# New written-out instruction orders on four engines, with projections half a group ahead of the keys

### What does this kernel compute?

```python
shift = silu(t) @ W_ada.T + b_ada
h = _ln(x, ln1_g, ln1_b) + shift
qkv = (h @ Wqkv.T).reshape(b, n, 3, H, HD)              # H 16, HD 64
q = _ln(qkv[:, :, 0].transpose(0, 2, 1, 3), qn_g, qn_b)
k = _ln(qkv[:, :, 1].transpose(0, 2, 1, 3), kn_g, kn_b)
v = qkv[:, :, 2].transpose(0, 2, 1, 3)
attn = softmax(einsum('bhnd,bhmd->bhnm', q, k) / sqrt(HD))
x = x + einsum('bhnm,bhmd->bhnd', attn, v).transpose(0, 2, 1, 3).reshape(b, n, H * HD) @ Wout.T
tok = x.reshape(-1, d)
gate = softmax(tok @ Wgate.T)
vals, idx = top_k(gate.T, bs // E)                      # E 8
idx_flat, w = idx.T.reshape(-1), vals.T
g = _ln(tok[idx_flat], mlp_g, mlp_b).reshape(k_cap, E, d)
y = gelu(einsum('ked,ehd->keh', g, fc1s) + b1s)
y = (einsum('keh,edh->ked', y, fc2s) + b2s) * w[..., None]
tok = tok.at[idx_flat].add(y.reshape(-1, d))
...
```

### Which lines change?

The loops over groups on TensorE, VectorE, ScalarE and GpSimd are replaced by straight lists of calls, in another order. Operations, tiles, buffers and transfers stay the same. Helpers are cut into smaller steps (the denominator and its reciprocal, the five steps of a gate probability, the copies of the own tokens' results), and each helper now holds the waits that its place in the loop had implied. On TensorE the first two projections of group g+1 come ahead of the scores of group g-1 (in the middle groups), and the head transposes of a group often stand next to each other. GpSimd clears the graph's tiles before the first statistics. The counts of the comparisons stand one by one between expert products, and the last three experts' second products come at the end.

```diff
+def own_free(i, j):
+    pe.wait_ge(t_copied, 4 * i)
+    pe.wait_ge(k_copied, i)
+    if j == 1 and i >= 2:
+        pe.wait_ge(at_copied, i - 1)
...
+def count_of(g):
+    if g == 0:
+        pe.wait_ge(gsub_done, 4)
+    pe.wait_ge(cmp_done, COMPARED.index(g) + 1)
+    last = count(cmp[:, g, :, :], first=(g == 0), last_one=(g == G - 1))
+    if g == G - 1:
+        last.then_inc(count_mm, 1)
...
 # TensorE
-for i in range(G):
-    g, g1, g2 = i, i - 1, i - 2
-    for r in range(4):
-        if g1 >= 0:
-            ...
-            heads_T(g1, r)
-            ...
-        if r == 0:
-            continue
-        queries_keys(g, r - 1)
-        ...
-    queries_keys(g, 3)
-    if g2 >= 0:
-        folded_values(g2)
-        weights_T(g2)
-    ...
-    if g1 >= 0:
-        ...
-        own_first(i)
-        scores(g1)
-        own_second(i)
-    if g2 >= 0:
-        logits(g2)
...
+scores(3)
+weights_T(2)
+shift_shares(4, 0)
+logits(2)
+shift_shares(4, 1)
+heads_T(4, 0)
+heads_T(4, 1)
+queries_keys(5, 2)
+queries_keys(5, 3)
+transpose_h(6)
+heads_T(4, 2)
+heads_T(4, 3)
+queries_keys(6, 0)
+queries_keys(6, 1)
+weights_T(3)
+own_probs(5, 0)
+scores(4)
...
+weights_T(5)
+own_output()
+logits(4)
+scores(6)
+heads_T(7, 0)
+folded_values(5)
+heads_T(7, 1)
+logits(5)
+heads_T(7, 2)
+heads_T(7, 3)
+own_transpose()
+folded_values(6)
+expert_first(0)
+expert_first(1)
+scores(7)
+expert_first(2)
+weights_T(6)
+expert_second(0)
+logits(6)
+expert_second(1)
+expert_first(3)
+expert_first(4)
+folded_values(7)
+weights_T(7)
+expert_second(2)
+expert_first(5)
+logits(7)
+expert_second(3)
+count_of(0)
+count_of(1)
+count_of(2)
+expert_second(4)
+count_of(3)
+count_of(4)
+expert_first(6)
+count_of(5)
+expert_first(7)
+count_of(6)
+count_of(7)
+expert_second(5)
+expert_second(6)
+expert_second(7)
...
 # VectorE, end of group 5 to the own tokens
+scale_heads(6, 3)
+denominator(5)
+square_sum(7, 0)
+copy_u4(4)
+one_over(5)
+square_sum(7, 1)
+affine_second(6, 2)
+compare(0)
+scale_heads(7, 0)
+square_sum(7, 2)
+square_sum(7, 3)
+own_tokens()
+scale_heads(7, 1)
+own_stats()
+scale_heads(7, 2)
+copy_u4(5)
+own_aggregate()
+scale_heads(7, 3)
+gate_max(1)
+gate_less(1)
+own_normalize()
...
 # ScalarE, from the last group on
+head_power(7, 3)
+affine(7, 0)
+affine(7, 1)
+gate_exp(1)
+affine(7, 2)
+affine(7, 3)
+exponent(6)
+gelu_table()
+hidden(0)
 hidden(1)
+copy_aT(6)
+exp_table()
 gate_exp(2)
+exponent(7)
+gelu_table()
 hidden(2)
 hidden(3)
+copy_aT(7)
 hidden(4)
+exp_table()
 gate_exp(3)
+gelu_table()
+hidden(5)
+hidden(6)
+hidden(7)
```

More of the change, by code:

```diff
@@ L427, in _ @@
                     PT(rstd2[:, :], vpe2[:, :], neghalf[:, 0:1], ALU.pow).then_inc(rstd2_done, 1)
+            clear_graph()
+            token_rstd(1)
+            token_rstd(2)
+            divide(0)
+            divide(1)
+            own_place(0)
+            shifts_scales()
+            divide(2)
+            own_place(1)
+            adjacency()
+            divide(3)
+            own_place(2)
+            small_sums()
+            gate_sums()
+            divide(4)
+            own_place(3)
+            ordered_table()
+            divide(5)
+            own_rstd()
+            divide(6)
             for k in range(4):
@@ new lines, in gelu_table, with exp_table, copy_folds, copy_gate_blocks @@
+            def gelu_table():
+                load_table(ACT.Gelu_apprx_tanh)
+            def exp_table():
+                load_table(ACT.Exp)
+            def copy_folds():
+                act.wait_ge(wu_mm, 1)
+                CP(w_u[:, :], WU).then_inc(wu_done, 1)
+                CP(ada_raw[:, :, :, :].rearrange("p k j b -> p (k j b)"), ADA).then_inc(wu_done, 1)
+            def copy_gate_blocks(par):
+                act.wait_ge(wg_mm, 1)
+                rs = slice(HD * par, HD * (par + 1))
+                CP(wg_blk[rs, :, par, :], own_bank(1, 1)[rs, 0:PAIRS * E].rearrange("p (r e) -> p r e", e=E)).then_inc(wg_done, 1)
@@ new lines, in copy_probs, with copy_oT @@
+            def copy_probs(j):
+                act.wait_ge(own_mm, j + 1)
+                CP(own_p[:, 4 * j:4 * j + 4, :], own_bank(5, j).rearrange("p (e t) -> p e t", e=4)).then_inc(own_copied, 1)
+            def copy_oT(j):
+                act.wait_ge(av_mm, j + 1)
+                CP(oT[:, 4 * j:4 * j + 4, :], own_bank(6, j).rearrange("p (r t) -> p r t", r=4)).then_inc(o_copied, 1)
+            square(0, 0)
+            centred(2)
+            head_log(0, 0)
+            head_power(0, 0)
@@ new lines, in _ @@
+            square(0, 1)
+            square(0, 2)
+            head_log(0, 1)
+            square(0, 3)
+            affine(0, 0)
+            head_power(0, 1)
+            head_log(0, 2)
+            head_power(0, 2)
+            head_log(0, 3)
+            head_power(0, 3)
+            square(1, 0)
+            affine(0, 1)
+            head_log(1, 0)
+            square(1, 1)
+            head_power(1, 0)
+            affine(0, 2)
+            square(1, 2)
+            square(1, 3)
+            head_log(1, 1)
@@ new lines, in _ @@
+            head_log(1, 2)
+            head_power(1, 1)
+            head_power(1, 2)
+            affine(0, 3)
+            copy_gate_blocks(0)
+            head_log(1, 3)
+            head_power(1, 3)
+            copy_gate_blocks(1)
+            square(2, 0)
+            affine(1, 0)
+            exponent(0)
+            affine(1, 1)
+            head_log(2, 0)
+            head_power(2, 0)
+            copy_folds()
+            affine(1, 2)
+            affine(1, 3)
+            square(2, 1)
@@ new lines, in _ @@
+            square(2, 2)
+            copy_aT(0)
+            head_log(2, 1)
+            square(2, 3)
+            head_log(2, 2)
+            head_power(2, 1)
+            head_power(2, 2)
+            copy_values(0)
+            exponent(1)
+            head_log(2, 3)
+            head_power(2, 3)
+            copy_values(1)
+            affine(2, 0)
+            square(3, 0)
+            square(3, 1)
+            affine(2, 1)
+            head_log(3, 0)
+            head_log(3, 1)
+            head_power(3, 0)
@@ new lines, in _ @@
+            affine(2, 2)
+            square(3, 2)
+            head_power(3, 1)
+            affine(2, 3)
+            head_log(3, 2)
+            square(3, 3)
+            head_power(3, 2)
+            square(4, 0)
+            head_log(3, 3)
+            copy_qW()
+            head_power(3, 3)
+            copy_aT(1)
+            head_log(4, 0)
+            head_power(4, 0)
+            square(4, 1)
+            copy_gates()
+            affine(3, 0)
+            head_log(4, 1)
+            exponent(2)
@@ new lines, in _ @@
+            head_power(4, 1)
+            square(4, 2)
+            affine(3, 1)
+            affine(3, 2)
+            square(4, 3)
+            affine(3, 3)
+            square(5, 0)
+            head_log(4, 2)
+            square(5, 1)
+            head_power(4, 2)
+            head_log(4, 3)
+            copy_aT(2)
+            copy_shares(0)
+            exponent(3)
+            head_power(4, 3)
+            head_log(5, 0)
+            copy_shares(1)
+            head_log(5, 1)
+            head_power(5, 0)
@@ new lines, in _ @@
+            head_power(5, 1)
+            gate_exp(0)
+            affine(4, 0)
+            affine(4, 1)
+            square(5, 2)
+            square(5, 3)
+            affine(4, 2)
+            affine(4, 3)
+            square(6, 0)
+            head_log(5, 2)
+            head_log(5, 3)
+            head_power(5, 2)
+            head_power(5, 3)
+            copy_aT(3)
+            copy_probs(0)
+            head_log(6, 0)
+            square(6, 1)
+            copy_probs(1)
+            exponent(4)
@@ new lines, in _ @@
+            affine(5, 0)
+            head_power(6, 0)
+            affine(5, 1)
+            square(6, 2)
+            affine(5, 2)
+            affine(5, 3)
+            square(6, 3)
+            head_log(6, 1)
+            copy_aT(4)
+            head_power(6, 1)
+            square(7, 0)
+            head_log(6, 2)
+            head_log(6, 3)
+            head_power(6, 2)
+            head_power(6, 3)
+            copy_oT(0)
+            copy_oT(1)
+            exponent(5)
+            affine(6, 0)
@@ new lines, in _ @@
+            affine(6, 1)
+            square(7, 1)
+            affine(6, 2)
+            affine(6, 3)
+            head_log(7, 0)
+            head_power(7, 0)
+            square(7, 2)
+            square(7, 3)
+            head_log(7, 1)
+            head_power(7, 1)
+            head_log(7, 2)
+            copy_aT(5)
+            head_power(7, 2)
+            head_log(7, 3)
+            head_power(7, 3)
[3 more added lines that the diff above has]
+            affine(7, 2)
@@ L741, in denominator, with gate_max, gate_less @@
                 V.reciprocal(rden[:, :], den[:, :]).then_inc(rden_done, 1)
-            def gate_logits(n, steps=range(2)):
+            def gate_max(n):
+                gs = slice(*BATCHES[n])
```

(357 more changed lines are left out.)

336 lines of the change are left out of this document (80 added, 256 removed).

### Where does the old version spend its time?

One profiled execution on the slowest core, in us unless ns is written; L12 is line 12 of the kernel. 1 busy time (PEld: TensorE's weight loads), 2 busy tenths in 40 slices (PEclk: granted clock), 3 DMA queues, 4 the chain that ended last, 5 costly groups with the idle time before them and its releaser, 6 DMA issues.

```text
span 146.8 us, 4925 instructions; the slowest of 8 cores (143.8 to 146.8 us)
## 1 busy us (share of the span) xinstructions
PE 134.3 (91%) x1964; PEld 98.1 (67%) x1964; DVE 110.7 (75%) x257; ACT 111.6 (76%) x250; POOL 34.4 (23%) x61
## 2 busy tenths in 40 slices
PE   7799999999999998979999977899999999899981
PEld 5486858656656656547587665788799666568741
DVE  0358979967999988799989999896996563343583
ACT  3135897978898997979989953999999468675380
POOL 8220005220045080187392202200000130110000
PEclk9999999999999999999999999999999999999998
DMA  4899995840802505208000000000000000000000
GB/s 121 218 321 299 351 342 175 278 157 0 280 10 71 219 4 189 102 0 285 10 7 0 4 4 0 4 0 4 0 4 2 7 0 0 0 0 0 4 0 22
DMA packets 4063, 12.84 MB, mean 87 GB/s; under 512 B 708, under 2 KB 1352, under 8 KB 3784
## 3 DMA queue, kind: packets, MB, share of 16 engines
q1 hardware_dynamic: 3896, 12.39, 25.9%
q10 hardware_dynamic: 144, 0.13, 0.3%
HBM read 12.45 MB, written 0.07 MB: 85 GB/s over the span
## 4 chain that ended last, share of the span: by engine, by line
PE 64%; ACT 16%; issue 7%; DVE 7%; DMA 3%; POOL 1%; SPq 0%; ACTq 0%; DVEq 0%
PE PS_ALL L1037 14%; PE PS_ALL L1057 7%; PE PS_ALL L1030 6%; PE PS_ALL L1257 4%; PE PS_ALL L1043 3%; ACT kT L504 3%; DMA fc<-in_wqk 3%; PE PS_ALL L1067 3%; PE PS_ALL L1241 2%; ACT hid L526 2%; PE PS_ALL L1392 2%; ACT sq L476 2%; ACT aT L515 1%; PE PS_ALL L1224 1%; PE PS_ALL L1387 1%
## 5 line engine op out<-in xcount | busy, mean ns | idle before, releaser
L1037 PE MATMUL PS_ALL<-wqk,hT 128*128 128x512 f32 x64 | 32.0, 598 | 0.0
L705 DVE TENSOR_TENSOR qkn<-PS_ALL,rstd 128x512 f32<-128x512 f32 x32 | 21.9, 686 | 3.0 <-ACT rstd L488 2.7
L697 DVE TENSOR_REDUCE ss<-sq 128x8 f32<-128x512 f32 x32 | 21.3, 680 | 2.1 <-ACT sq L476 1.5
L476 ACT ACTIVATE sq<-PS_ALL 128x512 f32<-128x512 f32 x32 | 18.2, 592 | 3.1 <-PE PS_ALL L1037 2.8
L1057 PEld LDWEIGHTS PS_ALL<-early,qkn 128*128 128x128 f32 x128 | 14.8, 143 | 8.2 <-issue 4.4
L1057 PE MATMUL PS_ALL<-early,qkn 128*128 128x128 f32 x128 | 18.5, 276 | 1.8 <-DVE x_all L864 1.8
L504 ACT ACTIVATE kT<-PS_ALL,early 64x512 f32<-64x512 f32 x24 | 18.3, 768 | 0.1
L496 ACT ACTIVATE qT<-PS_ALL,early 128x512 f32<-128x512 f32 x16 | 11.7, 776 | 3.1 <-PE PS_ALL L1057 2.9
L361 POOL TENSOR_TENSOR smx<-smx,rden 128x512 f32<-128x512 f32 x6 | 6.3, 1047 | 32.8 <-DVE rden L741 32.8
L1030 PE MATMUL PS_ALL<-fc,early 128*128 128x256 f32 (+3 forms) x40 | 13.5, 440 | 0.0
L482 ACT ACTIVATE vpe<-ss,eps 128x8 f32<-128x8 f32 x32 | 9.6, 299 | 4.1 <-DVE ss L697 4.0
(11 more groups left out here) (213 smaller groups left out, 264.1 us busy)
## 6 DMA issues: line engine op xcount, KB each, us to landing
fc<-in_fc SPq DMA_DIRECT2D x8, 512.0 KB, 4.3
mid_sb<-in_mid SPq DMA_DIRECT2D x1, 1666.0 KB, 16.4
rows_sb<-in_rows SPq DMA_DIRECT2D x1, 1286.0 KB, 21.6
fc<-in_wqk SPq DMA_DIRECT2D x4, 256.0 KB, 5.9
mid_sb<-in_ada SPq DMA_DIRECT2D x1, 512.0 KB, 7.8
wout_nat<-in_wout_nat SPq DMA_DIRECT2D x1, 512.0 KB, 8.6
wv_nat<-in_wv_nat SPq DMA_DIRECT2D x1, 512.0 KB, 10.9
wv<-in_wv SPq DMA_DIRECT2D x1, 512.0 KB, 11.7
```

What stands on the lines that cost most here:

```text
L476: AC(sq[:, c % 2, :], qk_bank(c), ACT.Square).then_inc(sq_done, 1)
L697: V.tensor_reduce(ss[:, 8 * c:8 * (c + 1)], sq[:, c % 2, :].rearrange("p (h d) -> p h d", d=HD), AX.X, ALU.add).then_inc(ss_done, 1)
L705: V.tensor_tensor(heads(qkn[:, cs]), heads(qk_bank(c)), over(rstd[:, 8 * c:8 * (c + 1)], 8, HD), ALU.mult).then_inc(qkn_done, 1)
L1037: M(qk_bank(c), hT[:, P * g:P * (g + 1)], wqk[:, CH * c:CH * (c + 1)], start=True, stop=True).then_inc(qk_mm, 1)
```

### How long did it take before?

| | |
|---|---|
| time, median of 3 | 163.71 us |
| lowest, highest | 148.32, 164.59 us |
| profiled execution | 148.63 us |
| its span, slowest core | 146.8 us |
| spans of the eight cores | 143.8 to 146.8 us |
| TensorE matmul busy | 134.3 us (91%) |
| TensorE weight load busy | 98.1 us (67%) |
| VectorE busy | 110.7 us (75%) |
| ScalarE busy | 111.6 us (76%) |
| GpSimd busy | 34.4 us (23%) |
| granted TensorE clock of the slowest core | 0.996 |

### Did it help?

Change in run time: -2.8%.

| | before | changed |
|---|---|---|
| median | 156.87 us (n = 4) | 144.69 us (n = 4) |
| lowest, highest | 148.32, 164.59 us | 143.41, 145.81 us |
| profiled execution | 148.63 us | 145.81 us |
| TensorE matmul busy, slowest core | 134.3 us (91%) | 133.6 us (93%) |
| VectorE busy | 110.7 us (75%) | 109.6 us (76%) |

The ratio is 0.972, 95% interval 0.966 to 0.978; taken again on another occasion it was 0.972, interval 0.967 to 0.978. The median of before is held up by two of its four executions (163.71 and 164.59 us), and the ratio compares the others, 148.3 to 150.0 us, with those of the changed kernel at 143.4 to 145.1 us.

A forecast was written before the change was run, and what follows sets the result against it. Bound: holes of TensorE, the fullest of three nearly full engines, about 8 us; 4.3 us filled takes the profiled 148.6 us to 144.3 us, range 140.5 to 149.5 us.

The forecast's parts named there:

- What bounds the kernel, and by how much it can shrink: First projection to last expert: gain bounded by holes of TensorE, the fullest engine; about 8 us available, 4.3 us filled.
- What it was measured from: Whole kernel: the forecast subtracted its gain from the profiled execution's 148.6 us, giving 144.3 us.
- Start and tail unchanged: Before the first projection and after the last expert: over 32 us together, said to stay as they are.
- Where the holes go: 77.5 to 103.6 us: some 21 us of TensorE work in 26.1; four groups before about 2 us of holes.
- The comparison: Ahead of the own tokens' statistics: comparison 0, 1.13 us on the chain, moves away and so helps fill holes.
- Holes as a sum: TensorE's holes counted stretch by stretch, first projection to last expert: about 8 us in all, 4.3 us taken as filled.
- The strongest way to the other side: Eight groups: one late input also holds up next projections, about 0.4 us each, making 151.8 us; slower by over 2%: 0.14.
- The slack of the run-ahead: In the groups: projections half a group ahead give the square, sum, power, scale ring slack; no separate size given.

### Why the time was right and the account of it was not

The main cause of the measured outcome is a lead of projections: about half a group of them runs ahead, it is there from group 4 on (of groups 0 to 7), and the order of the last turn keeps it, so that squares, sums and scaled heads come earlier when the own tokens' work comes up in turn 7 of the loop over groups. On the same core the first projection of the last group started at 69.8 instead of 75.6 us, its last scaled head at 83.9 instead of 87.7, and the first Gelu table was loaded at 88.05 instead of 92.05 us; TensorE was busy 9.80 instead of 7.62 of the 10 us between 80 and 90, ScalarE 8.85 instead of 6.01. Taking the lead away by moving six projections back behind the scores turned 0.972 of the old time into 1.024. Keeping the old order until turn 2, 4, 6 and 7 gave 0.975, 0.983, 0.992 and 0.988 (the last two can't be told apart). With the new order up to turn 6 and the old one behind it, which drops the lead, nothing was gained (1.014).

- **What bounds the kernel, and by how much it can shrink.** The forecast was that the work stays, that TensorE has about 8 us of holes, and that 4.3 us of them would be filled, from 148.6 to 144.3 us. The bound was right and the time came out: one and the same core went from 144.0 to 139.8 us, 4.2 us, and the whole took 144.69 us. But the 4.3 of 8 was taken without a working, so that it met 4.2 is luck, and no run measured the 8.
- **What it was measured from.** The forecast took off from the profiled execution's 148.6 us without saying that the stated median of before, 163.71 us, was another thing. Against that median its 144.3 us promises 12%, and 2.8% were measured. As a forecast of how much the change takes off that median, this step failed: two of before's three executions then known were at 163.71 and 164.59 us, and the change is measured from 148.3 to 150.0 us, where its other executions lie.
- **Start and tail unchanged.** Right for the tail (the feed-forward blocks and the graph attention): 32.1 and 32.0 us on the same core.
- **Where the holes go.** About 5 of the 8 us of holes were put between 77.5 us and the middle of the experts, with a remark that the table loads stay. The place was half right. The experts gave nothing: from the first Gelu table load to their end it was 19.86 us before and 19.74 changed. All of the 4.0 us was there by the first of those loads.
- **The comparison.** The forecast read 1.13 us of a comparison ahead of the own tokens' sum as a cause that the change removes. This step failed. Moved alone, behind the tokens' statistics, it changed nothing (ratio 1.001, 0.997 to 1.004): TensorE's wait for the tokens fell from 1.8 to 0.6 us and one for the gate logits rose from 0.3 to 1.4 us. VectorE stood idle there for only 0.2 us between 83 and 89 us, so the length of one instruction on the chain was not a price: the next in its list took its place.
- **Holes as a sum.** The forecast counted holes and a share of them filled, as if each stretch had its own. This step failed too. The new order of the end alone gave 1.2%, that of the first part alone gave nothing, together they gave 2.8%. When the order was changed in turn 7 or 6, TensorE waited once for 1.3 or 1.4 us for ScalarE's copy of the queries; in turn 7 that copy stood behind an exponent whose input VectorE had not got to. With the new order from turn 4 or 6 the lead was complete, but the transposes of the next to last group started at 76.6 and 76.9 us instead of 74.7, and a quick core took 142.5 and 142.6 us. With it from turn 2 they started at 74.7, and a quick core took 140.4 us. So the lead costs about 2 us when it is built in a full turn and none of it is left to see when it is built in turns 2 and 3; what covers it there was not isolated, and a part of the 2 us may be the joint of two orders.
- **The strongest way to the other side.** It was said that a fixed order could let one late input hold up the next group, with eight waits of 0.4 us at 151.8 us. In the full change that did not occur. With the six projections back behind the scores it did, at 152.28 us: scores waited 1.9 us for keys in two waits, the weights' transposes 1.7 us in one, and between 60 and 70 us VectorE and ScalarE fell to 6.61 and 6.65 us. The mechanism was real, and in this order the run-ahead prevents it; that the two times lie close is chance.
- **The slack of the run-ahead.** The forecast spoke of slack for the ring of square, sum, power and scale, and gave it no price. Its price in this order is 5% of the time, more than the whole gain; that doesn't make it the gain, since the old order is built to live without it.

Left open: which single engine's list matters most at the end, since no run changed more than one comparison or six projections of one engine alone. The Trainium skill ("PSUM — Partial Sum Buffer", section "Engine vs sequencer instructions") says that the queues of ScalarE, VectorE and GpSimd are strict first in, first out; with the order changed in turn 7, ScalarE's exponent waited 0.96 us for VectorE while the copy that TensorE needed stood right behind it, which agrees.

### What carries over to other kernels?

When three engines are all about 90% busy and each runs a fixed list, judge an order by how far ahead the producer is when the hard stretch begins. Try to build that lead early: here it cost about 2 us in a full turn and nothing visible in the first turns. Test a suspected instruction by moving it alone before counting its length as a gain. Compare kernels on one core that shows no stop of its own, at a common instruction such as the first table load, and state which time a forecast starts from.

### What did the runs show of the hardware?

In the changed kernel's profile the slowest core, core 7, spanned 144.0 us where core 6 spanned 139.8, with the same instructions. Two things come together. The chain of waits on core 7:

```profile
29.58 2.02 issue
31.61 0.37 PE PS_ALL L1356
31.98 0.59 PE PS_ALL L1379 x32
32.56 2.01 PE PS_ALL L1334 x2
```

and its busy time there; the 0.83 is the granted clock:

```profile
30.00:40.00 10.00, 8.39 (x116) 4.74 (x116) 5.75 (x11) 6.14 (x15) 0.00 (x0) 0.83 0.34 129
```

TensorE stopped for 2.02 us for no reason that the profile names, and behind the stop the granted clock was at its lower level (1.2 of 2.4 GHz) for part of the stretch: two projection products took 2.01 us against 0.86 to 1.06 elsewhere. By the first projection of group 3, at 39.6 us on core 7 and 35.4 us on core 6, the whole 4.2 us were lost. Core 2 had a stop of 1.20 us at the same place and kept its clock (granted 1.00 from 30 to 40 us); core 6 had none. What the stop is stays open. It sets the time of an execution, since the slowest core counts.
